# Scattering tokens right behind their index, and one copy per row tile, in a four-layer fp32 kernel

## The chip, the cores and the metric

The kernel runs on one core of a Trainium2 chip. The metric is the device time of one execution in microseconds (us), which here is that core's time. A TensorE clock that is given as 1.00 is the higher of its two levels (2.4 GHz), and 0.50 the lower (1.2 GHz).

## The reference, cut to what matters

Four stages follow each other, each with a layernorm ahead of it and a residual add behind it, on x of 4 batches x 512 tokens x 256 values in fp32:

```python
x = x + attention0(layernorm(x))   # 16 query heads on 8 key heads of 128, window of 128 tokens
x = x + moe(layernorm(x))          # 16 experts, the best 6 per token, and one shared expert
x = x + attention1(layernorm(x))   # 16 heads of 16, all 512 tokens see each other, bias
x = x + mlp(layernorm(x))          # ternary weights, 256 -> 1024 -> 256, gelu

# moe, for t = 2048 tokens
logits = xf @ gate_w.T; probs = softmax(logits)
routing_weights, selected = top_k(probs, 6)
combine[t, selected] += routing_weights
gate_up = einsum('th,eoh->teo', xf, w1); act = silu(gate) * up
moe_out = einsum('te,tei,ehi->th', combine, act, w2) + shared_expert(xf)
```

## The kernel before, in words

**Five queues, written by hand.** Each engine (TensorE = PE, VectorE = DVE, ScalarE = ACT, GpSimd = POOL, and SyncE = SP, which only issues transfers) has its own program, in which instructions run in the order written. Semaphores hold an instruction back until others have counted far enough; whatever stands behind a waiting instruction on its engine waits too. Nothing reorders the work: the order is that of loops over a step number and of small tables that say at which step something extra is done.

**The mixture of experts.** The 2048 tokens are 16 tiles of 128 rows, in two groups of 8 tiles. A *unit* is 128 rows times one expert: PE computes `gate_up`, ACT the silu, DVE the product (`gated`) and a low part (`split_act`), PE transposes and multiplies down. The PE loop counts k. Units k = 0 to 31 are the shared expert (two halves for each of 16 tiles). Units k = 32 to 157 are 126 *slots*: 128 gathered rows that belong to one expert, 63 slots for each group. All engines walk the same k, each a step or two apart.

**Routing.** For group 0, DVE makes top-k, ranks and the row index of each token and expert in steps k = 0 and 1 (`route`, `place_tokens`; the index is line 1180). POOL then *scatters*: 8 tiles x 6 experts = 48 indirect transfers (line 672) write normalised rows into the DRAM table `xs`. The slots read that table back in order: `load_rows(i)` (line 488) on SP, in a ring of 3 buffers (`XG_RING`), so the load of slot i waits for the turning of slot i-3 on PE (line 1841). The first load waits until all 48 scatters of its group have landed (line 484). Group 1 is indexed at k = 44 and scattered behind that. When all slots of a group have stored their outputs (`ys`, line 493), POOL *gathers* them with add, 24 transfers per batch (line 682).

**Weights in two parts.** fp32 products are made of a high and a low fp32r part. For each expert, ACT makes the high part (`high_weights`, at the steps of `HIGH_AT`) and either DVE (`LOW_AT`) or POOL (`LOW_BY_POOL`) the low part (`low_weights`: one instruction on 128x960, one on 64x256). `high_weights(n)` shares a scratch tile with n-2, so it waits for the low part of n-2. POOL has experts 0 to 3. Here n is the expert plus 2, for the two shared halves.

**POOL's order ahead of the scatter.** Low part of expert 0, layernorm of batch 2, low part of expert 1, then `rstd(3)` (line 572) and `rows_apply(3)` (line 650), which normalises the 4 tiles of batch 3, low parts of experts 2 and 3, and then all 96 scatters.

**SP's order in the slots.** SP's loop counts j. At each j it issues the load of slot j and the store of slot j-8. Late in it, the first heads of the next attention are already computed, at k = 133 to 139 (`HEADS_AT`). Their queries and keys go to DRAM in 12 copies of 256 KB (`keep_copies`, line 506: two tiles, queries and keys, three copies each) and come back stacked (`stack_pair`, line 518: two loads of 256 KB per pair of heads). The copies are issued six behind j = 112 and six behind j = 116, the first four pairs' stacks at j = 118 to 121. All of these use SP's one queue, in which transfers are issued in order.

Of the kernel before, what the change touches and what calls it, by code (L numbers as in the profile page):

```python
# [13 lines left out]
F32 = mybir.dt.float32  # L14
# [9 lines left out]
TT = SEQ // P  # L24
# [70 lines left out]
def build(nc, dram, out):  # L95
    with ExitStack() as ctx:
# [278 lines left out]
        LOW_BY_POOL = (0, 1, 2, 3)  # L375
        LOW_AT = {k + 1: e for k, e in HIGH_AT.items() if e not in LOW_BY_POOL}
# [6 lines left out]
        STACKS_AT = (118, 119, 120, 121)  # L383
# [31 lines left out]
        def _(sp):  # L415
# [78 lines left out]

            def keep_copies(b, tile):

                if b >= 1:
                    for s in range(STACK_RING):
                        sp.wait_ge(stacked[s], STACKED * (2 * (b - 1) + tile + 1))
                for which in range(2):  # L500
                    if b == 0:
                        sp.wait_ge(qk1_split, 2 * tile + which + 1)
                    else:
                        sp.wait_ge(raw_used, (raw_before(b) if tile else raw_before(b - 1) + 4) + which + 1)
                    for copy, part in enumerate(COPIES[which]):
                        sp.dma_start(copies[tile, which, :, copy * HD1:(copy + 1) * HD1, :],
                                     qk1[part][:, tile, which, :].bitcast(F32)).then_inc(copies_kept[tile], 16)

            def stack_pair(b, n):

                k = b * PAIRS + n
                if n % PAIRS_T == 0:
                    sp.wait_ge(copies_kept[n // PAIRS_T], KEPT_COPIES * (b + 1))
                if k >= STACK_RING:
                    sp.wait_ge(st_ready, (k - STACK_RING + 1) * 2 * TT)
                for which, dst in enumerate((qst, kst)):
                    h = n % PAIRS_T * 2
                    sp.dma_start(dst[:, n % STACK_RING, :].bitcast(F32),
                                 copies[n // PAIRS_T, which, h:h + 2].rearrange("h r f -> (h r) f")
                                 ).then_inc(stacked[n % STACK_RING], 16)  # L520

            sp.wait_ge(rows_kept, 2 * 16)
            for j in range(SLOTS + 8):
# [4 lines left out]
                if j == 112:  # L528
                    keep_copies(0, 0)
                if j == 116:  # L530
                    keep_copies(0, 1)
                if j in STACKS_AT:
                    stack_pair(0, STACKS_AT.index(j))
# [26 lines left out]
        def _(pool):  # L560
# [104 lines left out]
            def scatter(g):  # L665

                pool.wait_ge(index_ready, g + 1)
                if g == 0:
                    pool.wait_ge(xs_cleared, 2 * 16)
                for t in tiles_of(g):  # L670
                    for e in range(TOP_K):
                        nc.gpsimd.indirect_dma_start(  # L672
                            out=x_rows[g][:, :], out_offset=bass.IndirectOffsetOnAxis(ap=index[:, t, e:e + 1], axis=0),
                            in_=rows_in(t), in_offset=None).then_inc(scattered[g], 16)
# [22 lines left out]
            low_weights(SHARES + LOW_BY_POOL[1])  # L697
            rstd(3)
            rows_apply(3, range(TT))
            for e in LOW_BY_POOL[2:]:  # L700
                low_weights(SHARES + e)
            scatter(0)
            scatter(1)
# [125 lines left out]
        def _(dve):  # L829
            V = nc.vector  # L830

            def x_tile(b, t):
                return x_res[:, bass.ds(b * TT + t, 1), :].rearrange("p a d -> p (a d)")
# [388 lines left out]
            for k in range(UNITS + 2):  # L1222
                if k in LOW_AT:
                    low_weights(SHARES + LOW_AT[k])
                if k == 2:
                    dve.wait_ge(xn_ready, 2 * TT)
                    norm_stats(3, 3)
                if 0 <= k - LN1_AT < TT:
# [1063 lines left out]
```

## Time and profile before

| | us |
|---|---|
| median of 3 runs | 1392.41 (1391.89 to 1400.99) |
| the profiled execution | 1394.84 |
| its span, first to last instruction | 1393.1 |
| PE busy in the span | 1263.2 (91%) |
| DVE, ACT, POOL busy | 1056.2, 799.1, 767.4 |
| mean granted TensorE clock | 0.949 |

All times in what follows count from the start of the span. The first attention lasts to about 595 us, the mixture of experts from there to 1007, the second attention and the MLP to the end. Shares of the whole span tell little of a change that touches two short stretches; what decides is which wait ends last in the stretches 605 to 702 us (shared expert and scatter) and 934 to 990 us (last slots). Waits are put down to the engine and line that ended them.

### The profile page before, as it was taken

The numbers are of one execution on the slowest core, as the hardware profiler recorded it, in microseconds if no ns is written. First come the engines' busy times: TensorE is split into PE (matmuls) and PEld (weight loads), VectorE is DVE, ScalarE is ACT, GpSimd is POOL, SyncE is SP. The second block draws the span as 40 slices with busy tenths as digits, with TensorE's granted clock in tenths as the row PEclk, the third lists the DMA queues.
The fourth block names the chain that finished last, engine by engine and source line by source line (L and its number), as shares of the span: only waits on it lengthen the run. The fifth ranks groups of instructions, "written<-read, shape, count | busy, mean of one in ns | idle before, by whom it ended". The sixth has DMA issues, their size and how long they took to land.

```text
span 1393.1 us, 27612 instructions
## 1 busy us (share of the span) xinstructions
PE 1263.2 (91%) x7958; PEld 1017.4 (73%) x7958; DVE 1056.2 (76%) x3034; ACT 799.1 (57%) x2273; POOL 767.4 (55%) x906
## 2 busy tenths in 40 slices
PE   5799999999999999958789999996897689999998
PEld 3588988998899889757778899996743244444477
DVE  6889999999999999848667666663574568788455
ACT  3765565556555655536446666653454466766656
POOL 5766666665666566567705703776077574324121
PEclk9999999999999999978989999998967899999999
DMA  5299710000000000243236747968554565332001
GB/s 180 78 339 282 220 59 2 1 2 1 1 1 1 1 2 1 110 179 119 103 89 198 237 143 184 200 150 179 180 106 99 137 156 142 117 122 65 0 17 45
DMA packets 98930, 148.00 MB, mean 106 GB/s; under 512 B 10244, under 2 KB 76164, under 8 KB 98308
## 3 DMA queue, kind: packets, MB, share of 16 engines
q1 hardware_dynamic: 79604, 118.02, 27.3%
q0 software_dynamic: 19184, 28.23, 9.8%
q8 instruction: 72, 1.18, 0.4%
q14 instruction: 70, 0.57, 0.2%
HBM read 101.81 MB, written 75.15 MB: 127 GB/s over the span
## 4 chain that ended last, share of the span: by engine, by line
PE 52%; DVE 15%; POOL 14%; issue 5%; DMA 3%; ACT 3%; SPq 1%; DVEq 0%; POOLq 0%; ACTq 0%
PE ps L2037 4%; POOL xs L672 4%; PE ps L2076 4%; PE ps L1700 3%; PE ps L1787 3%; PE ps L1701 3%; PE ps L1702 3%; PE ps L1743 3%; PE ps L1874 3%; PE ps L1873 3%; PE ps L1875 3%; POOL rope L613 2%; PE ps L1913 2%; PE ps L2166 2%; PE ps L1841 2%
## 5 line engine op out<-in xcount | busy, mean ns | idle before, releaser
L1263 DVE TENSOR_REDUCE nm<-ps 128x1 f32<-128x512 f32 x256 | 166.1, 684 | 82.0 <-PE ps L2037 81.5
L682 POOL DMA_INDIRECT x_res<-ys,index x96 | 149.2, 1554 | 121.6 <-DMA ys<-y_out 88.0
L1620 ACT ACTIVATE pT<-ps 128x512 f32<-128x512 f32 x256 | 143.2, 599 | 85.9 <-PE ps L2050 84.2
L1083 DVE SCALAR_TENSOR_TENSOR act_in<-ps,w_col,sg 128x176 f32<-128x176 f32 x252 | 72.5, 329 | 82.5 <-ACT sg L1527 82.0
L1700 PE MATMUL ps<-wqkv_lo,xnT_hi 128*128 128x512 f32 x256 | 126.7, 495 | 7.9 <-DVE xnT_lo L888 3.3
L613 POOL TENSOR_TENSOR rope<-rope 128x384 f32<-128x384 f32 x128 | 132.5, 1035 | 0.0
L1787 PE MATMUL ps<-qkT 128*128 128x128 f32 x896 | 122.0, 277 | 0.1
L2037 PE MATMUL ps<-kst,qst 64*128 64x512 f32 x256 | 108.0, 498 | 13.9 <-DMA kst<-copies 11.5
L609 POOL TENSOR_TENSOR msq<-ssum,eps_sum 128x3 f32<-128x3 f32 x128 | 25.0, 195 | 172.5 <-DVE ssum L985 172.5
L2050 PE MATMUL ps<-qsm,kst 64*128 64x512 f32 x256 | 113.3, 500 | 6.1 <-ACT pT L1620 5.7
L611 POOL TENSOR_TENSOR rms<-msq,minus_half 128x3 f32<-128x3 f32 x128 | 110.3, 862 | 10.0
L1442 ACT ACTIVATE rope<-ps 128x384 f32<-128x384 f32 x128 | 62.7, 490 | 86.5 <-PE ps L1702 84.9
L1787 PEld LDWEIGHTS ps<-qkT 128*128 128x128 f32 x896 | 110.9, 193 | 0.9 <-issue 0.4
L1427 ACT ACTIVATE probT<-ps 128x256 f32<-128x256 f32 x128 | 49.1, 384 | 106.6 <-PE ps L1816 80.5
L2037 PEld LDWEIGHTS ps<-kst,qst 64*128 64x128 f32 x256 | 45.4, 204 | 87.5 <-DVE nm L1263 44.4
L672 POOL DMA_INDIRECT xs<-late_rows,index x72 | 72.4, 1006 | 65.3 <-DVE index L1180 43.7
L1475 ACT ACTIVATE yT<-ps,nmax 128x128 f32<-128x128 f32 x256 | 92.5, 374 | 25.0 <-DVE nmax L965 24.6
L1527 ACT ACTIVATE sg<-ps 128x176 f32<-128x176 f32 x158 | 50.2, 317 | 94.9 <-PE ps L1875 94.6
L949 DVE TENSOR_TENSOR yT<-yT,rsums 128x256 f32<-128x256 f32 x112 | 102.2, 913 | 2.6
L1701 PE MATMUL ps<-wqkv_hi,xnT_lo 128*128 128x512 f32 x256 | 103.3, 404 | 0.0
L1702 PE MATMUL ps<-wqkv_hi,xnT_hi 128*128 128x512 f32 x256 | 103.0, 402 | 0.0
L1743 PE MATMUL ps<-parted,v 128*128 128x256 f32 x384 | 99.3, 381 | 2.0 <-POOL parted L599 1.6
(283 smaller groups left out, 4186.7 us busy)
## 6 DMA issues: line engine op xcount, KB each, us to landing
xs<-in_c_zero SPq DMA_DIRECT2D x2, 8568.0 KB, 83.3
yT<-xs SPq DMA_DIRECT2D x126, 136.0 KB
ys<-y_out SPq DMA_DIRECT2D x126, 128.0 KB
w_raw<-in_wexp SPq DMA_DIRECT2D x1, 10944.0 KB, 38.0
wex<-w_raw SPq DMA_DIRECT2D x16, 608.0 KB, 8.5
copies<-qk_hi SPq DMA_DIRECT2D x32, 256.0 KB
qst<-copies SPq DMA_DIRECT2D x32, 256.0 KB, 2.8
kst<-copies SPq DMA_DIRECT2D x32, 256.0 KB, 3.6
```

Of the source, the lines that this page charges most:

```text
L613: nc.gpsimd.tensor_tensor(rope1[:, s, :], rope1[:, s, :], rope2[:, s, :], ALU.add).then_inc(rotated, 1)
L672: nc.gpsimd.indirect_dma_start(out=x_rows[g][:, :], out_offset=bass.IndirectOffsetOnAxis(ap=index[:, t, e:e + 1], axis=0), in_=rows_in(t), ...
L682: nc.gpsimd.indirect_dma_start(out=x_res[:, t, :], out_offset=None, in_=y_rows[GROUP_OF[b]][:, :], in_offset=bass.IndirectOffsetOnAxis(ap= ...
L1263: V.tensor_reduce(nm1[:, n % 2, t, col:col + 1], ps[:, 1 + s1_slot(p), :], AX.X, ALU.max, negate=True).then_inc(s1_max, 1)
L1620: A(pT1[:, u % 2, 2 * (m % 2) + h, c, :], ps[:, 4 + e % 2, :], ACT.Exp, scale=SCALE1).then_inc(p1_ready, 1)
L1700: MM(out, left[0], right[1], start=first, stop=False, skip_group_check=True)
L1701: MM(out, left[1], right[0], start=False, stop=False, skip_group_check=True)
L1702: return MM(out, left[0], right[0], start=False, stop=last, skip_group_check=True)
L1743: ins = MM(ps[:, 6, 0:2 * P], v0[:, (m if part else m - GROUPS) % V_RING, :], parted[:, r, part].rearrange("p h f -> p (h f)"), start=part ...
L1787: ins = MM(bank[:, h, part, :], qkT[:, m % K_RING, h, :], qkT[:, (m if part else m - GROUPS) % K_RING, 2, :], start=not alone(m) and h == ...
L2037: MM(ps[:, 1 + s1_slot(p), :], qst[rows, n % STACK_RING, t * P:(t + 1) * P], kst[rows, n % STACK_RING, :], start=True, stop=True).then_inc ...
L2050: MM(ps[:, 4 + e % 2, :], kst[rows, m % STACK_RING, c * P:(c + 1) * P], qsm[rows, m % 2, :], start=True, stop=True).then_inc(st_ready, 1)
```

## The change

Three things are moved; no instruction computes anything else than before.

1. POOL's scatter of group 0 stands directly behind the low part of expert 1. The first two tiles (12 transfers) go first, then `rstd(3)`, then the other 36 and group 1.
2. To make room, DVE takes the low parts of experts 2 and 3 (at its steps k = 2 and 3) and the normalising of batch 3 (4 instructions at k = 8).
3. SP issues the 12 copies one per step at j = 108 to 119, instead of 6 and 6, and the first 8 stack loads one per step at j = 120 to 127, instead of two per step at 118 to 121.

```diff
--- before.py
+++ after.py
@@ -372,15 +372,15 @@
                     {0: 34, 1: 36, 2: 38, 3: 40, 4: 42, 5: 44, 6: 46, 7: 48, 8: 50})
         RANKS_AT = (0, 41)
         HIGH_AT = {1: 3, **{3 + 2 * n: 4 + n for n in range(EXPERTS - 4)}}
-        LOW_BY_POOL = (0, 1, 2, 3)
-        LOW_AT = {k + 1: e for k, e in HIGH_AT.items() if e not in LOW_BY_POOL}
+        LOW_BY_POOL = (0, 1)
+        LOW_AT = {k + 1: e for k, e in {**{k: e for k, e in HIGH_AT.items() if e >= 4}, 1: 2, 2: 3}.items()}
         NEXT_AT = lambda b: 4 if b == 0 else 1
         TURN_AT = lambda b: ((5, 2), (5, 6)) if b == 0 else ((3, 6), (4, 0))
         AHEAD_AT = lambda b: ((6, 3), (7, 1)) if b == 0 else ((4, 5), (5, 3))
         TURN1_AT = LN1_AT + 6
         HEADS_AT = (133, 135, 137, 139)
         VALUES_AT = (151, 153)
-        STACKS_AT = (118, 119, 120, 121)
+        COPIES_AT, STACKS_AT = 108, 120
 
         def s1_slot(p):
 
@@ -492,32 +492,36 @@
                 sp.wait_ge(y_kept, i + 1)
                 sp.dma_start(y_rows[group_at(i)][rows_at(i), :], y_out[:, i % Y_RING, :]).then_inc(y_stored[i % Y_RING], 16)
 
+            def keep_copy(tile, which, copy):
+
+                sp.dma_start(copies[tile, which, :, copy * HD1:(copy + 1) * HD1, :],
+                             qk1[COPIES[which][copy]][:, tile, which, :].bitcast(F32)).then_inc(copies_kept[tile], 16)
+
             def keep_copies(b, tile):
 
-                if b >= 1:
-                    for s in range(STACK_RING):
-                        sp.wait_ge(stacked[s], STACKED * (2 * (b - 1) + tile + 1))
+                for s in range(STACK_RING):
+                    sp.wait_ge(stacked[s], STACKED * (2 * (b - 1) + tile + 1))
                 for which in range(2):
-                    if b == 0:
-                        sp.wait_ge(qk1_split, 2 * tile + which + 1)
-                    else:
-                        sp.wait_ge(raw_used, (raw_before(b) if tile else raw_before(b - 1) + 4) + which + 1)
-                    for copy, part in enumerate(COPIES[which]):
-                        sp.dma_start(copies[tile, which, :, copy * HD1:(copy + 1) * HD1, :],
-                                     qk1[part][:, tile, which, :].bitcast(F32)).then_inc(copies_kept[tile], 16)
+                    sp.wait_ge(raw_used, (raw_before(b) if tile else raw_before(b - 1) + 4) + which + 1)
+                    for copy in range(3):
+                        keep_copy(tile, which, copy)
+
+            def stack_half(b, n, which):
+
+                k = b * PAIRS + n
+                if which == 0 and n % PAIRS_T == 0:
+                    sp.wait_ge(copies_kept[n // PAIRS_T], KEPT_COPIES * (b + 1))
+                if which == 0 and k >= STACK_RING:
+                    sp.wait_ge(st_ready, (k - STACK_RING + 1) * 2 * TT)
+                h = n % PAIRS_T * 2
+                sp.dma_start((qst, kst)[which][:, n % STACK_RING, :].bitcast(F32),
+                             copies[n // PAIRS_T, which, h:h + 2].rearrange("h r f -> (h r) f")
+                             ).then_inc(stacked[n % STACK_RING], 16)
 
             def stack_pair(b, n):
 
-                k = b * PAIRS + n
-                if n % PAIRS_T == 0:
-                    sp.wait_ge(copies_kept[n // PAIRS_T], KEPT_COPIES * (b + 1))
-                if k >= STACK_RING:
-                    sp.wait_ge(st_ready, (k - STACK_RING + 1) * 2 * TT)
-                for which, dst in enumerate((qst, kst)):
-                    h = n % PAIRS_T * 2
-                    sp.dma_start(dst[:, n % STACK_RING, :].bitcast(F32),
-                                 copies[n // PAIRS_T, which, h:h + 2].rearrange("h r f -> (h r) f")
-                                 ).then_inc(stacked[n % STACK_RING], 16)
+                for which in range(2):
+                    stack_half(b, n, which)
 
             sp.wait_ge(rows_kept, 2 * 16)
             for j in range(SLOTS + 8):
@@ -525,12 +529,13 @@
                     load_rows(j)
                 if j >= 8:
                     store_y(j - 8)
-                if j == 112:
-                    keep_copies(0, 0)
-                if j == 116:
-                    keep_copies(0, 1)
-                if j in STACKS_AT:
-                    stack_pair(0, STACKS_AT.index(j))
+                if COPIES_AT <= j < COPIES_AT + 12:
+                    n = (j - COPIES_AT) // 3
+                    if (j - COPIES_AT) % 3 == 0:
+                        sp.wait_ge(qk1_split, n + 1)
+                    keep_copy(n // 2, n % 2, (j - COPIES_AT) % 3)
+                if STACKS_AT <= j < STACKS_AT + 2 * STACK_RING:
+                    stack_half(0, (j - STACKS_AT) // 2, (j - STACKS_AT) % 2)
                 if j == SLOTS - 60:
                     sp.wait_ge(y_used, SHARED_UNITS)
                     sp.dma_start(wqk1[1][:].rearrange("p c f -> p (c f)").bitcast(F32), heads_raw[:, 0:2 * KT * D]).then_inc(wqk1_loaded, 16)
@@ -662,12 +667,12 @@
                                         ).then_inc(w_split_p, 1)
                 pool.wait_ge(w_split_p, 2 * LOW_BY_POOL.index(n - SHARES) + 2)
 
-            def scatter(g):
+            def scatter(g, tiles):
 
                 pool.wait_ge(index_ready, g + 1)
                 if g == 0:
                     pool.wait_ge(xs_cleared, 2 * 16)
-                for t in tiles_of(g):
+                for t in tiles:
                     for e in range(TOP_K):
                         nc.gpsimd.indirect_dma_start(
                             out=x_rows[g][:, :], out_offset=bass.IndirectOffsetOnAxis(ap=index[:, t, e:e + 1], axis=0),
@@ -695,12 +700,10 @@
             rstd(2)
             rows_apply(2, range(TT))
             low_weights(SHARES + LOW_BY_POOL[1])
+            scatter(0, range(0, 2))
             rstd(3)
-            rows_apply(3, range(TT))
-            for e in LOW_BY_POOL[2:]:
-                low_weights(SHARES + e)
-            scatter(0)
-            scatter(1)
+            scatter(0, range(2, GT))
+            scatter(1, range(GT, NTILES))
             pool.wait_ge(y_added, BATCHES * TT)
             for s in range(Y_RING):
                 pool.wait_ge(y_stored[s], 16 * stores_of(0, s))
@@ -1225,6 +1228,12 @@
                 if k == 2:
                     dve.wait_ge(xn_ready, 2 * TT)
                     norm_stats(3, 3)
+                if k == 8:
+                    dve.wait_ge(ln_rstd, 4)
+                    dve.wait_ge(xn_ready, 3 * TT)
+                    for t in range(TT):
+                        V.tensor_scalar(rows_in(3 * TT + t)[:, 0:D], x_tile(3, t), bn_mvs[norm_slot(3)][:, t, 0:1],
+                                        ln_rss[norm_slot(3)][:, t:t + 1], ALU.subtract, ALU.mult).then_inc(xn_ready, 1)
                 if 0 <= k - LN1_AT < TT:
                     if k == LN1_AT:
                         for t in range(TT):
```

POOL from the low part of expert 1 on, as the program is written. Before (`ln_rs` is `rstd`, `late_rows` a normalised tile, `wex` an expert's weights):

```order
L661 TENSOR_TENSOR wex<-wex,w_t 64x256 [waits w_split_p]
L572 TENSOR_TENSOR ln_rs<-ln_ve,minus_half 128x4 [waits ln_var,w_split_p]
L650 TENSOR_SCALAR late_rows<-x_res,bn_mv,ln_rs 128x256 [waits ln_rstd]
L650 TENSOR_SCALAR late_rows<-x_res,bn_mv,ln_rs 128x256 x3
L658 TENSOR_TENSOR wex<-wex 128x960 [waits w_high]
L661 TENSOR_TENSOR wex<-wex,w_t 64x256 [waits w_split_p]
L658 TENSOR_TENSOR wex<-wex 128x960 [waits w_high,w_split_p]
L661 TENSOR_TENSOR wex<-wex,w_t 64x256 [waits w_split_p]
L672 DMA xs<-xn,index 8064x272 [waits xs_cleared,index_ready,w_split_p]
L672 DMA xs<-xn,index 8064x272 x23
L672 DMA xs<-late_rows,index 8064x272 x24
```

and now (the same lines stand 5 further down in the file):

```order
L666 TENSOR_TENSOR wex<-wex,w_t 64x256 [waits w_split_p]
L677 DMA xs<-xn,index 8064x272 [waits xs_cleared,index_ready,w_split_p]
L677 DMA xs<-xn,index 8064x272 x11
L577 TENSOR_TENSOR ln_rs<-ln_ve,minus_half 128x4 [waits ln_var]
L677 DMA xs<-xn,index 8064x272 [waits xs_cleared,index_ready]
L677 DMA xs<-xn,index 8064x272 x11
L677 DMA xs<-late_rows,index 8064x272 x24
```

Nine instructions have gone from ahead of the scatter, and one of them, `rstd(3)`, stands inside it.

DVE behind the index, from step k = 2. Before:

```order
L1180 TENSOR_SCALAR index<-places 128x64 [waits placed]
L1081 TENSOR_TENSOR act_in<-ps,sg 128x176 [waits silu_ready]
L1081 TENSOR_TENSOR act_in<-ps,sg 128x48
L1090 TENSOR_TENSOR xnT_lo<-ps,xnT_hi 128x256 [waits act_high]
L839 BN_STATS bn_st<-x_res 128x6 [waits xn_ready]
```

and now (3 lines further down; the instructions of step 8 stand behind the "..." of many rows that are as before):

```order
L1183 TENSOR_SCALAR index<-places 128x64 [waits placed]
L1084 TENSOR_TENSOR act_in<-ps,sg 128x176 [waits silu_ready]
L1084 TENSOR_TENSOR act_in<-ps,sg 128x48
L1093 TENSOR_TENSOR xnT_lo<-ps,xnT_hi 128x256 [waits act_high]
L1020 TENSOR_TENSOR wex<-wex 128x960 [waits w_high]
L1021 TENSOR_TENSOR wex<-wex,w_t 64x256
L842 BN_STATS bn_st<-x_res 128x6 [waits xn_ready]
...
L1235 TENSOR_SCALAR late_rows<-x_res,bn_mv,ln_rs 128x256 [waits xn_ready,ln_rstd]
L1235 TENSOR_SCALAR late_rows<-x_res,bn_mv,ln_rs 128x256 x3
```

The low part of expert 2 stands behind the index, so the index is not put off; that of expert 3 follows one step later.

SP where the copies begin. Before, at j = 112:

```order
L488 DMA yT<-xs 128x272 [waits w_picked,row_turned]
L493 DMA ys<-y_out 128x256 [waits y_kept]
L506 DMA copies<-qk_hi 8x16x512 [waits qk1_split]
L506 DMA copies<-qk_hi 8x16x512
L506 DMA copies<-qk_lo 8x16x512
L506 DMA copies<-qk_hi 8x16x512 [waits qk1_split]
L506 DMA copies<-qk_lo 8x16x512
L506 DMA copies<-qk_hi 8x16x512
L488 DMA yT<-xs 128x272 [waits w_picked,row_turned]
```

and now, from j = 108:

```order
L488 DMA yT<-xs 128x272 [waits w_picked,row_turned]
L493 DMA ys<-y_out 128x256 [waits y_kept]
L497 DMA copies<-qk_hi 8x16x512 [waits qk1_split]
L488 DMA yT<-xs 128x272 [waits w_picked,row_turned]
L493 DMA ys<-y_out 128x256 [waits y_kept]
L497 DMA copies<-qk_hi 8x16x512
L488 DMA yT<-xs 128x272 [waits w_picked,row_turned]
L493 DMA ys<-y_out 128x256 [waits y_kept]
L497 DMA copies<-qk_lo 8x16x512
L488 DMA yT<-xs 128x272 [waits w_picked,row_turned]
```

A row load now stands behind one copy, where it stood behind six.

## Rows read from the trace of the kernel before

**Rows 1.** Waits, 610 to 702 us: engine line <- releaser: total us, times, longest.

```profile
DVE act_in L1081 <- ACT sg L1527: 20.1, 13, 10.6
PE ps L1913 <- DVE xnT_lo L1090: 14.8, 12, 9.4
...
PE ps L1841 <- DMA yT<-xs: 11.3, 1, 11.3
```

**Rows 2.** Timeline: start, us, instruction [idle before <-releaser]; at 628.68 DVE step 4, 640.72 step 8.

```profile
613.86 0.20 DVE L1180 TENSOR_SCALAR index<-places 128x64 int32<-128x64 f32 x1
...
628.68 1.20 DVE L1017 TENSOR_TENSOR wex<-wex 128x960 fp32r<-128x960 f32 x1
629.90 0.42 DVE L1018 TENSOR_TENSOR wex<-wex,w_t 64x256 fp32r<-64x256 f32 x1
...
640.72 1.15 DVE L1017 TENSOR_TENSOR wex<-wex 128x960 fp32r<-128x960 f32 x1
...
616.83 1.04 POOL L572 TENSOR_TENSOR ln_rs<-ln_ve,minus_half 128x4 f32<-128x4 f32 x1 [11.96 <-DVE ln_ve L846]
617.97 4.83 POOL L650 TENSOR_SCALAR late_rows<-x_res,bn_mv,ln_rs 128x256 f32<-128x256 f32 x4
...
629.17 1.72 POOL L672 DMA_INDIRECT xs<-xn,index  x1 [0.30 <-POOL wex L661]
...
625.87 1.00 ACT L1497 ACTIVATE wex<-wex 128x960 fp32r<-128x960 f32 x1 [10.14 <-POOL wex L661]
```

**Rows 3.** Windows, scatters (line 672): us, POOL busy (count), PEclk, DMA share, GB/s.

```profile
629.17:647.24 18.07, 14.42 (x12) 0.79 0.24 86
647.24:697.40 50.16, 39.49 (x36) 0.97 0.36 126
```

**Rows 4.** Timeline of POOL: one scatter of the usual length.

```profile
656.74 0.96 POOL L672 DMA_INDIRECT xs<-xn,index  x1 [0.30 <-issue]
```

**Rows 5.** Line 881, a normalising on DVE: ns min/median/max, first and last start.

```profile
L881 DVE TENSOR_SCALAR xn<-x_res,bn_mv,ln_rs x16: 401/404/668, 5.0 to 515.1; 128x256 f32<-128x256 f32 x16
```

**Rows 6.** The chain of waits, 690 to 703 us: start, us, what.

```profile
696.44 2.49 DMA xs<-late_rows,index
...
699.00 2.17 DMA yT<-xs
...
701.22 0.69 PE ps L1841 x2
```

**Rows 7.** Windows: us, PE PEld DVE ACT POOL busy (count), PEclk, DMA share, GB/s.

```profile
700.00:705.00 5.00, 3.78 (x16) 3.71 (x17) 1.39 (x8) 0.61 (x2) 0.00 (x0) 0.50 0.41 110
```

**Rows 8.** Timeline of SP: loads and copies; start, us in issue.

```profile
934.47 0.32 SPq L488 DMA_DIRECT2D yT<-xs  x1
...
946.75 1.33 SPq L506 DMA_DIRECT2D copies<-qk_hi  x2
...
954.77 1.71 SPq L488 DMA_DIRECT2D yT<-xs  x1
```

**Rows 9.** Timeline of PE: the turning of slots 109, 110, 113 and 120.

```profile
944.80 0.38 PE L1841 MATMUL ps<-ident,yT 128*128 128x128 f32 x2
946.80 0.38 PE L1841 MATMUL ps<-ident,yT 128*128 128x128 f32 x2
...
965.55 0.69 PE L1841 MATMUL ps<-ident,yT 128*128 128x128 f32 x2 [10.89 <-DMA yT<-xs]
...
985.98 0.38 PE L1841 MATMUL ps<-ident,yT 128*128 128x128 f32 x2
```

**Rows 10.** DMA queues, 946.7 to 966 us: SP's queue; packets, MB, share of 16 engines.

```profile
q1 hardware_dynamic: 1883, 2.58, 45.2%
```

**Rows 11.** The same for 980 to 990 us.

```profile
q1 hardware_dynamic: 2576, 3.39, 95.5%
```

**Rows 12.** Timeline of POOL: the 16th and the 24th gather of batch 1.

```profile
946.68 1.55 POOL L682 DMA_INDIRECT x_res<-ys,index  x1 [0.30 <-issue]
...
965.94 1.55 POOL L682 DMA_INDIRECT x_res<-ys,index  x1 [1.85 <-DMA x_res<-ys,index]
```

## The prediction, written before the changed kernel was run

> **What bounds the kernel now.** PE is busy for nine tenths of the span, so I looked for the places where it is not. The table of waits for the shared expert's stretch came first [rows 1]: PE stands 9.4 us once for DVE in the middle of it, and 11.3 us at its end for the first slot's rows. The timeline says what lies behind both [rows 2]. The index is there at 614.06 (613.86 + 0.20), and POOL is idle, waiting for batch 3's statistics until 616.83. Then it normalises batch 3, does two low parts, and only at 629.17 starts to scatter: 15.1 us after the index. In the same queue ACT waits 10.14 us, until 625.87, for the low part of expert 2; DVE and PE stand behind ACT. That is the 9.4 us. The chain of waits then runs through all 48 scatters (68.2 us, 629.17 to 697.40 [rows 3]), the landing of the last, 2.5 us, the load of slot 0, 2.2 us, and PE goes on at 701.22 [rows 6]. So the second wait is the scatter's, and PE, which was ready at 701.22 - 11.3 = 689.9, is the earlier one.
>
> The second place is the last slots. SP's timeline shows six copies from 946.75 and the next row load only at 954.77 [rows 8]; the other six follow four slots later. PE turns slot 110 at 946.80 and slot 113 only at 965.55, after 10.89 us of idleness [rows 9]. One slot takes 2.0 us (944.80 to 946.80), so slot 120 would be turned at 946.80 + 10 x 2.0 = 966.8; it is turned at 985.98. 19.2 us are lost there. That is the most the third part of the change can bring.
>
> **Part 1, the scatter.** It starts when the index is there, at about 614.3 instead of 629.17, since POOL is idle then and the low part of expert 2 stands behind the index on DVE. The 48 transfers took 68.2 us. `rstd(3)` now lies among them: 1.04 and the usual 0.30 gap, 1.3 us. What DVE does beside them lengthens some: the one at 629.17 meets the low part of 628.68 and takes 1.72 instead of 0.96 [rows 2, 4]. In all, 48 take 53.9 us busy where 48 x 0.96 is 46.1, so 7.8 us of lengthening for 12 low parts and the routing's tables, some 0.6 us each. Two more low parts now lie beside the scatter: 1.2 us. Four normalisings of 0.40 [rows 5] meet it too; each could cost nothing or its whole length, 0 to 1.6 us; I take nothing, as the nearest row, the low part, costs well under half its own length, and keep 1.6 for the range. End: 614.3 + 68.2 + 1.3 + 1.2 = 685.0, against 697.4. The landing and the load behind it stay. Gain 12.4 us; I say 12, bounds 10 and 17 (the upper one if no scatter is lengthened, and PE is then the later).
>
> The Trainium skill speaks of this in SBUF — State Buffer, in its part on the shared port pair: a DVE instruction in a two-port mode, which `tensor_scalar` can enter, shuts GpSimd out for its whole length, while `tensor_tensor` takes only the read side, which is inferred not to disturb descriptor writing. By that the normalisings would cost all their 1.6 us and the low parts nothing, an estimate of 0.4 us more than mine; the row with 1.72 beside a `tensor_tensor` speaks against its second half.
>
> **Is PE ready by then?** ACT no longer waits for POOL. DVE pays two low parts (1.20 + 0.42 each [rows 2], 3.2 us) in steps 2 and 3. It reached step 4 at 628.68; without the 10.6 us in which it waited for ACT [rows 1] and with the 3.2 us it gets there at about 621.3, 7.4 us sooner. The normalisings add 1.6 at step 8. PE is done with the shared expert at about 689.9 - 7.4 + 1.6 = 684.1, and the first slot's rows are there at 701.22 - 12.4 = 688.8. PE still waits, some 5 us: the scatter remains what ends last, and DVE's added 4.8 us are covered by that wait. If that cover were gone they would cost up to 4.8 us. One new wait: DVE's step 8 needs `rstd(3)`, which POOL reaches after 12 scatters of 1.5 us [rows 3], at about 614.3 + 18.1 + 1.3 = 633.7. DVE came to step 8 at 640.72 [rows 2] and, 7.4 sooner, gets there at 633.3. A tie, 0 to 3 us, and inside the same cover. Behind DVE there stand `gated` and with it PE. Batch 3's rows themselves are turned only from k = 22 on.
>
> TensorE ran at half clock from 700 to 705 [rows 7], behind the long wait. With a wait of 5 us that may or may not go; 2 us at most, which I leave to the range.
>
> **Part 2, the copies.** Nothing is removed: the same 12 copies of 256 KB, the same eight stack loads, in the same queue. They start at j = 108, whose load is issued at 934.47 [rows 8], so 12.3 us sooner, while rows are still being loaded in time. What decides is how much the queue moves. With batch 1's gathers beside it, it moved 2.58 MB in 19.3 us [rows 10], 134 GB/s, though six copies were queued in it; without gathers 342 GB/s [rows 11]. A step with a copy moves 136 + 128 + 256 KB = 0.53 MB: 4.0 us at 134 GB/s, twice what PE needs. The gathers are the other half of this. Contended, the last eight took 19.3 us (946.68 to 965.94 [rows 12]), 2.4 us each; in the new order 14 remain from 935.5 on, so they go on to about 969 and their landings to about 972. Until then SP's queue moves 37.5 us x 134 GB/s = 5.0 MB. Slot 120's row has 12 x 0.53 + 0.14 = 6.5 MB ahead of it and in it; the other 1.5 MB take 4.4 us at 342 GB/s. With a load's 2 us it is there at about 978.5. Against 985.98: gain 7.5 us. Bounds: no gain (the burst's own rate holds to the end: 6.5 MB / 134 GB/s = 48.5 us, 983, gain 3, and a few us lost to the stack loads that come later) and 19.2 us (all hidden). I take 7.5, since the rate with copies in the queue is measured and the bytes are the same.
>
> The Trainium skill, DMA: Bandwidth & Descriptors, on queues and rings, says that each of the 16 engines takes turns between the queues that have work, packet by packet. If SP's queue so gets half of the engines' time beside the gathers, that is by the same rows 0.5 x 342 = 171 GB/s, slot 120 is there at about 974.5 and the gain is 11.5; the row with 45.2% of the time and 134 GB/s is what I go by.
>
> The stacks of the first pair of heads are issued two steps later than now, 4 us; PE needs them behind the last slot, 20 us on. Behind the slots everything (gathers of batches 2 and 3, second attention, MLP) waits for PE or for the last stored slot, so it moves along unchanged.
>
> **Sum.** 12 + 7.5 = 19.5 us. Against the profiled execution's 1394.84 that is 1375.3; its span is 1393.1. The median of the runs is 2.4 us lower, 1392.41, and from there I get 1373.
>
> **The rivals.**
> - *The copies spread bring nothing.* The queue is full either way, and a starved row load costs the same in small pieces as in two large ones. For it: 4.0 us per step beside the gathers. Against: 12.3 us of queue time ahead of the old burst are used, and in the old order SP stood still between the bursts. Gain 12 to 13.5, time 1380. Chance 0.17.
> - *The copies vanish wholly.* If the queue takes more than 0.53 MB / 2.0 us = 265 GB/s. Against: the rate under gathers. 12 + 17, time 1363. Chance 0.12.
> - *Slower: rows starve behind the copies.* The place is j = 108 to 119. The new order puts all 12 copies beside the gathers, where 4 to 8 were. With part 1's 12 us in hand the kernel turns slower if slot 120 comes after 998, so when a step costs over 5.3 us, or SP's queue moves under 100 GB/s; slower by 14 us from 82 GB/s on. Measured with copies in it: 134. Time then 1396 to 1408. Chance 0.04, half of it beyond 1%.
> - *The scatter's place is not what ends the wait*: `rstd(3)` between the scatters makes DVE and PE the later ones, or the weights of the last experts come late. DVE would have to lose 5 us more than worked out. Part 1 brings 6, time 1379. Chance 0.07.
> - *My forecast*: both parts about as worked out, a gain of 14 to 26. Chance 0.60.
>
> **The numbers.** 1% is 13.9 us, about what can be told here from no change. The forecast and the wholly hidden copies lie beyond it, and a part of the two middle cases: faster 0.76, within 1% 0.21, slower 0.03. The range reaches from the hidden copies to a gain of 9.5: 1362 to 1383.
>
> **What the new profile would show.** First scatter at 614 to 615, three engines without the 10 us wait behind it; `rstd(3)` between the 12th and 13th; PE's wait for the first rows 3 to 7 us instead of 11.3, ended by the load, at 688 to 690. In the last slots no wait of 10 us, but several of 1 to 2 us on row loads, and slot 120 some 7 us less behind. Wrong would be: PE's first slot later than 692; a wait of DVE for `ln_rs` over 3 us; SP's queue above 180 or below 110 GB/s while copies and gathers run; or a new wait of PE on the stacks.

## The result and the profile after

The changed kernel took **1380.24 us** (median of 1377.69, 1380.24 and 1385.37) against 1392.41 before: ratio 0.9893, 95% interval 0.9866 to 0.992. In the last of the experiments' rounds, over six runs, it took 1381.75 us against 1396.74 of the kernel before beside it: ratio 0.9903, interval 0.9879 to 0.9927. The profiled execution took 1380.24 us, with a span of 1378.5, 14.6 less than the one before. Forecast were 1373, a range of 1362 to 1383, and 19.5 us of gain. The time is in the range, and is just what the rival had by which the spread copies bring nothing (1380); the profile shows that it came about in another way.

**The scatter.** Timeline of POOL after the change, and the chain of waits behind it (start, us, what):

```profile
614.42 1.90 POOL L677 DMA_INDIRECT xs<-xn,index  x1 [10.08 <-issue]
...
632.43 1.56 POOL L577 TENSOR_TENSOR ln_rs<-ln_ve,minus_half 128x4 f32<-128x4 f32 x1
...
684.34 0.96 POOL L677 DMA_INDIRECT xs<-late_rows,index  x1 [0.30 <-issue]
```

```profile
684.34 2.49 DMA xs<-late_rows,index
...
686.90 2.14 DMA yT<-xs
689.05 0.04 issue
689.09 0.69 PE ps L1850 x2
```

The first transfer starts at 614.42 instead of 629.17; slot 0 is turned at 689.09 instead of 701.22 [rows 2, 6]. That is 12.1 us. From 614.42 to the end of the last transfer (685.30) are 70.9 us; I had worked out 68.2 + 1.3 + 1.2 = 70.7. The table of waits from 600 to 700 shows the same from PE's side: the 11.3 us [rows 1] have become 6.2.

```profile
PE ps L1850 <- DMA yT<-xs: 6.2, 1, 6.2
```

**A row that I had not foreseen.** Timeline of DVE, then of POOL, of the changed kernel, at slot 90 (`w_pick` is the small product by which DVE takes a slot's weights out of the row; `low_heads` on POOL makes the low parts of the second attention's weights):

```profile
885.84 4.20 DVE L1069 CUSTOM_DVE_ANT_0 w_pick<-yT,one_hot 128x16 f32<-128x16 f32 x1
```

```profile
885.81 2.97 POOL L715 TENSOR_TENSOR wqk_lo<-wqk_lo,wqk_hi 128x1024 fp32r<-128x1024 f32 x1
888.16 1.84 POOL L715 TENSOR_TENSOR wv_lo<-wv_lo,wv_hi 128x512 fp32r<-128x512 f32 x1
```

An instruction that takes 0.16 us at other slots takes 4.20 here and ends at 890.04, just where POOL's pair ends (890.00). No idle time stands in the row: the wait is inside its length, so it is in no table of waits and DVE counts as busy. In the kernel before the same three lay a little otherwise; the timelines of DVE and POOL there:

```profile
900.40 0.86 DVE L1066 CUSTOM_DVE_ANT_0 w_pick<-yT,one_hot 128x16 f32<-128x16 f32 x1
```

```profile
898.84 2.39 POOL L712 TENSOR_TENSOR wqk_lo<-wqk_lo,wqk_hi 128x1024 fp32r<-128x1024 f32 x1
901.20 1.30 POOL L712 TENSOR_TENSOR wv_lo<-wv_lo,wv_hi 128x512 fp32r<-128x512 f32 x1
```

`w_pick` came late in the first of the two and waited 0.7 us for its end. Now it comes 0.03 us behind POOL's start. The lead at the `w_pick`s falls from 12.4 us at slot 90 to 9.3 at slot 91 and 8.1 at slot 94. Slot 0's lead of 12.1 us has become 8.2 by slot 108, whose row load is issued at 926.23 instead of 934.47 [rows 8].

**The last slots.** SP's timeline, slots 111 and 112 (load, store, copy of each), the share of SP's queue from 926 to 946 us, and PE's turnings of slots 112 to 114, 117 and 120:

```profile
939.25 1.93 SPq L488 DMA_DIRECT2D yT<-xs  x1
941.22 1.28 SPq L493 DMA_DIRECT2D ys<-y_out  x1
942.54 1.01 SPq L497 DMA_DIRECT2D copies<-qk_lo  x1
943.66 0.92 SPq L488 DMA_DIRECT2D yT<-xs  x1
...
968.13 0.41 SPq L488 DMA_DIRECT2D yT<-xs  x1
```

```profile
q1 hardware_dynamic: 2097, 2.53, 44.6%
```

```profile
946.24 0.53 PE L1850 MATMUL ps<-ident,yT 128*128 128x128 f32 x2 [1.67 <-DMA yT<-xs]
951.03 0.44 PE L1850 MATMUL ps<-ident,yT 128*128 128x128 f32 x2 [0.18 <-DMA yT<-xs]
955.77 0.44 PE L1850 MATMUL ps<-ident,yT 128*128 128x128 f32 x2 [1.09 <-DMA yT<-xs]
...
966.78 0.44 PE L1850 MATMUL ps<-ident,yT 128*128 128x128 f32 x2 [0.55 <-DMA yT<-xs]
...
974.18 0.38 PE L1850 MATMUL ps<-ident,yT 128*128 128x128 f32 x2
```

The wait of 10.89 us [rows 9] is gone and six short ones have come, 0.2 to 1.7 us each and 4.7 in all. The step shown costs 4.4 us (939.25 to 943.66), the twelve from slot 108 to 120 3.5 on average, and the queue moves 2.53 MB in 20 us, 126 GB/s. Slot 120's load (968.13) is issued 41.9 us behind slot 108's, before 46.3. Slot 120 is turned at 974.18 instead of 985.98. Of these 11.8 us, 8.2 are part 1's, so part 2 brought **3.6 us**, where 7.5 were forecast.

Behind the slots the lead grows from 11.8 to 14.6 us by the end. TensorE ran at half of its 2.4 GHz for much of 1000 to 1100 us in both kernels, not at the same instants; mean granted clock of 1040 to 1100: 0.77 before, 0.84 now. In the second profile of the changed kernel (`after_again` below) the lead grew by 1.4 instead, from 12.3 to 13.7, with a mean granted clock of 0.78 there. I count it as no effect of the change, and the median gain of 12.2 us, where the profiled pair has 14.6, says the same.

### The profile page after: what moved, and what is told of

The parts are those of the page before. It is cut to its first block, busy times and chain, and to the rows that moved or that the text cites. A ratio compares the mean times of both kernels' runs of the same rounds, so it can differ in the third digit from the quotient of the medians.

```text
span 1378.5 us, 27612 instructions
## 1 busy us (share of the span) xinstructions
PE 1264.4 (92%) x7958; PEld 1018.0 (74%) x7958; DVE 1064.2 (77%) x3042; ACT 801.1 (58%) x2273; POOL 758.6 (55%) x898
## 4 chain that ended last, share of the span: by engine, by line
PE 50%; DVE 15%; POOL 13%; issue 6%; DMA 3%; ACT 3%; SPq 1%; DVEq 0%; ACTq 0%; POOLq 0%
PE ps L2046 4%; POOL xs L677 4%; PE ps L2085 4%; PE ps L1709 3%; PE ps L1710 3%; PE ps L1711 3%; PE ps L1796 3%; PE ps L1882 3%; PE ps L1883 3%; PE ps L1884 3%; POOL rope L618 2%; PE ps L1752 2%; PE ps L1922 2%; DVE ssum L988 2%; PE ps L1850 2%
## 5 line engine op out<-in xcount | busy, mean ns | idle before, releaser
L2046 PE MATMUL ps<-kst,qst 64*128 64x512 f32 x256 | 107.8, 496 | 13.7 <-DMA kst<-copies 11.0
L1436 ACT ACTIVATE probT<-ps 128x256 f32<-128x256 f32 x128 | 49.4, 386 | 106.9 <-PE ps L1825 80.7
```

The source lines that it names most:

```text
L2046: MM(ps[:, 1 + s1_slot(p), :], qst[rows, n % STACK_RING, t * P:(t + 1) * P], kst[rows, n % STACK_RING, :], start=True, stop=True).then_inc ...
```

## Experiments

Each change is against the changed kernel unless said otherwise. "Slots 108 to 120" is the time between the issues of their row loads on SP; "lead" is the time by which a kernel's profiled execution is ahead of the one before. The runs of the kernel before beside them had medians of 1395.5 to 1396.7 us, so ratios are what compares. The edits are shown with their operands shortened.

**Each part by itself.** `part1` has the kernel before with the scatter, batch 3's normalising and LOW_BY_POOL of the change; `part2` has only the copies and stacks.

> The scatter and batch 3's normalising as in the changed kernel; copies and stacks as before, in two bursts of six. My theory (each part brings its own gain, and what was seen beside them belongs to part 1): first scatter at 614.4, slot 0 turned at about 689 (12.2 us sooner), one w_pick of DVE of 3 to 4.5 us between 880 and 895 if it stands beside a low part of the second attention's weights on POOL, and the ten-us wait before slot 113 is back. Time 1392.4 - 12.2 + 4.2 = 1384, range 1380 to 1387. Rival, the 4.2 us are made by part 2's early copies or by chance: no instruction of DVE over 1 us in that stretch, time 1380. Rival, the gain of part 1 is given back in the last slots, as six copies meet more gathers there: 1389 and more.

> Copies one a slot from j = 108 and the stacks one a slot from j = 120; scatter and normalising as before. My theory (the queue beside the gathers is the limit, and the spread buys 3.5 to 4.4 us, as between slots 108 and 120 or 125 of the two traces): slot 0 at 701 as before, slots 108 to 120 take 42 us instead of 46.3, time 1388.5, range 1386 to 1391. Rival, part 2 brings its 7.5 us as forecast and the rest was lost to something else in the full change: 38.8 us for slots 108 to 120, time 1385. Rival, it brings nothing by itself: 46 us, time 1392.

Part 1: 1387.27 us, ratio 0.9936 (0.991 to 0.9961), 8.9 us (8.4 were expected). Slot 0 is picked at 689.33, slots 108 to 120 take 45.7 us. Its DVE row shows that the collision is its own:

```profile
885.85 3.86 DVE L1064 CUSTOM_DVE_ANT_0 w_pick<-yT,one_hot 128x16 f32<-128x16 f32 x1
```

Part 2: 1391.47 us over ten runs, ratio 0.9963 (0.9944 to 0.9982), 5.2 us; slots 108 to 120 in 44.9 us, only 1.4 less than before, and `w_pick` as before (0.87 at 899.95). The 42 us expected for these slots were missed, while the time gained 5.2 us where 3.9 were expected; why the profile shows less than the times is open. Less 0.64% and 0.37% make 1.01%, and the changed kernel gave 1.07% and 0.97%: within intervals of 0.2 to 0.3% each, the parts add.

**The long w_pick, in pieces.** `heads256`:

```diff
-  tensor_tensor(w[1], w[1], w[0], ALU.subtract).then_inc(wc_split, 1)
+  for c in range(0, width, 256):
+      ins = tensor_tensor(w[1][c:c+256], w[1][c:c+256], w[0][c:c+256], ALU.subtract)
+  ins.then_inc(wc_split, 1)
```

> The changed kernel, with the low parts of the second attention's weights (POOL's low_heads, one instruction of 1024 columns and one of 512 per partition row of wqk and wv) in pieces of 256 columns; the semaphore is raised by the last. My theory (a tensor_tensor of POOL and DVE's w_pick, both with two inputs in SBUF, shut each other out, and DVE's 4.20 us at 885.84 are the rest of POOL's two instructions): w_pick waits for one piece at most, 0.2 to 0.9 us; the shift of the row loads stays at 12 us past slot 96 instead of falling to 8.3, time 4 us under the changed kernel's, about 1376.5. Rival, the 4.2 us are w_pick's wait for something else (its rows' landing, or a gather), seen as length: an instruction of about 4 us stays, time 1380. Rival, the port is handed over only when POOL has nothing in a row: DVE is still held for the sum of the pieces, 3 to 4 us, time 1380.

1379.85 us, ratio 0.9872 (0.9841 to 0.9902). My theory, a wait for one instruction only, fell; the timelines of DVE and POOL show it:

```profile
886.52 4.49 DVE L1073 CUSTOM_DVE_ANT_0 w_pick<-yT,one_hot 128x16 f32<-128x16 f32 x1
```

```profile
886.26 3.37 POOL L718 TENSOR_TENSOR wqk_lo<-wqk_lo,wqk_hi 128x256 fp32r<-128x256 f32 x4
889.04 1.93 POOL L718 TENSOR_TENSOR wv_lo<-wv_lo,wv_hi 128x256 fp32r<-128x256 f32 x2
```

`w_pick` is held through all six pieces (to 891.0; they end at 890.97). As the pieces stand back to back, cutting them does not shorten the wait. The third theory on record was right here.

**The pieces apart.** `heads_paced` is `heads256` with one line more, ahead of each piece:

```diff
+  pool.wait_ge(w_picked, after + n)   # after = 91 for wqk, 95 for wv
```

> The changed kernel with low_heads in pieces of 256 columns, and each piece waits for the next w_pick of DVE to be done (w_picked of 91 to 96), so one piece of 0.5 to 0.9 us lies between two w_picks, which are 2.05 us apart, and POOL stands still between the pieces. Theory now (DVE's two-input instruction is not let in before POOL has come to the end of a row of two-input instructions): no w_pick over 0.5 us, shift of the slots stays at 13 us against the kernel before past slot 96, time 4 us under the changed kernel, 1376. Rival, the long w_pick has nothing to do with POOL's work: it stays at 4 us wherever the pieces lie, time 1380. Cost that could take the gain back: POOL is done with the pieces at about 897 instead of 890; its next work comes at 901.7, so nothing.

```profile
886.48 0.73 POOL L719 TENSOR_TENSOR wqk_lo<-wqk_lo,wqk_hi 128x256 fp32r<-128x256 f32 x1 [1.30 <-DVE w_col L1073]
```

No `w_pick` there is over 0.18 us, and the lead at the `w_pick`s of slots 90, 91 and 94 is 14.1, 14.2 and 14.2 us, where the changed kernel's is 12.4, 9.3 and 8.1. So the loss is removed where it arose. The total does not show it: 1378.73 us, ratio 0.9897 (0.9875 to 0.9919), five runs from 1371.19 (the profiled one) to 1382.72. The same pieces unpaced, with the collision in place, had 0.9872.

**The same work with one input.** `heads_one_input`:

```diff
-  tensor_tensor(w[1], w[1], w[0], ALU.subtract)
+  tensor_scalar(w[1], w[1], 0.0, None, ALU.mult)
```

> The changed kernel with low_heads as an instruction of one input: the same 1024 and 512 columns per row, multiplied by zero instead of the high part subtracted, so the products with the low parts are left out of the second attention. Theory (it is the second SBUF input of POOL's instruction that keeps DVE's w_pick out): no w_pick over 0.6 us beside it, and the slots keep 12 to 13 us against the kernel before past slot 96, as with the pieces paced. Rival (any POOL instruction that starts just ahead of a w_pick holds it): w_pick takes as long as what POOL has in a row, 2 to 4 us. For the time of the whole: 1376 by the theory if the 4 us are kept to the end, 1379 if later stages give them back, as seems to have been with the pieces paced (1378.7).

```profile
884.60 0.85 DVE L1069 CUSTOM_DVE_ANT_0 w_pick<-yT,one_hot 128x16 f32<-128x16 f32 x1
...
886.76 0.40 DVE L1069 CUSTOM_DVE_ANT_0 w_pick<-yT,one_hot 128x16 f32<-128x16 f32 x1
```

```profile
883.75 3.42 POOL L715 TENSOR_SCALAR wqk_lo<-wqk_lo 128x1024 fp32r<-128x1024 f32 x1
886.53 2.09 POOL L715 TENSOR_SCALAR wv_lo<-wv_lo 128x512 fp32r<-128x512 f32 x1
```

POOL is busy even longer, and `w_pick` gets in after 0.85 us, a little over the 0.6 expected. It starts in the midst of the first instruction and ends (885.45) well before that does (887.17). The lead stays, 13.7 us at slot 90 and 13.8 at slot 94. Time 1376.5 us, ratio 0.9868 (0.9845 to 0.9891).

The two cases differ in phase too: this `w_pick` comes 0.85 us behind POOL's start, the long ones 0.03 to 0.5. But the next one comes 0.23 us behind the start of POOL's second instruction and takes only 0.40, and the changed kernel itself has a `w_pick` beside POOL's normalising, which also has one input of full size:

```profile
906.69 0.44 DVE L1069 CUSTOM_DVE_ANT_0 w_pick<-yT,one_hot 128x16 f32<-128x16 f32 x1
```

```profile
902.92 4.85 POOL L732 TENSOR_SCALAR xn<-x_res,bn_mv,ln_rs 128x256 f32<-128x256 f32 x4 [0.19 <-POOL ln_rs L577]
```

So it is not enough that POOL works: beside its instructions with one such input `w_pick` is lengthened to 0.85 us at most, beside those with two it is held to the end of one or of all. A test of both kinds at the same phase was not run.

The Trainium skill, SBUF — State Buffer, on who interferes with whom, says of the port pair that DVE and GpSimd share: a DVE instruction with two SBUF inputs contends with a GpSimd instruction that reads SBUF, whichever starts first has the pair for its whole instruction, and the other is fully blocked. The rows agree in the main: `w_pick` reads `yT` and `one_hot`, and it stands for 4.20 us. They differ in two things: it was held through several instructions in a row (4.49 us over six), and it was let in within one that reads one input (it took 0.85 us beside one of 3.42).

**The changed kernel again**, for the chance in all this:

> The changed kernel itself, beside the same runs of the kernel before, to have both on one chip with many runs. Expected by both theories: a ratio of 0.988 to 0.991. In this profile: w_pick of about 4 us between 880 and 895, as it does not hang on chance; slots 107 to 120 in 44 us. If the long w_pick were a matter of chance it would be missing here in some way, and the shift of the slots would stay at 12.

1381.75 us, ratio 0.9903 (0.9879 to 0.9927); `w_pick` 4.17 us at 886.34, slots 108 to 120 in 40.1 us. The collision came in all six profiles that have part 1 and the two POOL instructions as they were (3.75 to 4.20 us, those of the three runs below among them).

**Gathers held back.** `gathers_late` issues six of batch 1's gathers as before and holds the others:

```diff
-  gather(1)
+  gather(1, range(6))
   pool.wait_ge(y_used, UNITS - 15)
   ... memsets ...
+  pool.wait_ge(y_used, UNITS - 8)
+  gather(1, range(6, TOP_K * TT))
```

> The changed kernel, with the last ten of batch 1's sixteen gathers held until slot 117's product is done (y_used of UNITS - 8), where POOL otherwise stands idle for 37 us. My theory (the copies are slow because the gathers share the DMA engines with them: 134 GB/s beside them, 342 without): the steps j = 110 to 119 take 2 to 2.5 us instead of 4.2, slots 108 to 120 take 26 to 32 us instead of 41.9, time 1367 to 1372, unless the held gathers come out behind the last store and push batch 2's back (up to 3 us of it lost). Rival, each DMA on SP's queue costs its 1 to 2 us whatever else runs (ring or write latency of 256 KB to DRAM): 38 to 42 us stay, time 1380 or, with the gathers later, 1382.

A batch has 24 gathers, so eighteen are held, not the ten of the text above. Slots 108 to 120 take 32.2 us instead of 41.9, at the edge of the theory's 26 to 32, and the lead at slot 125, the last, is 22.3 us, where the changed kernel has 11.7. The mean time of an issue on SP in that stretch falls from 1.03 to 0.48 us. Yet the total is 1383.40 us, ratio 0.9912 (0.9885 to 0.9939): nothing gained. PE's row says where it went, first the changed kernel, then this one:

```profile
1037.39 1.09 PE L1970 MATMUL ps<-ident,xn 128*128 128x128 f32 x4 [3.72 <-POOL xn L732]
```

```profile
1037.44 1.09 PE L1972 MATMUL ps<-ident,xn 128*128 128x128 f32 x4 [14.75 <-POOL xn L732]
```

POOL's timeline behind it: 34 gathers of 1.85 us in a row from 968.61, the last at 1029.65, and only then the normalising that PE waits for. DVE's statistics had been ready at 1020.1.

```profile
1029.65 1.55 POOL L687 DMA_INDIRECT x_res<-ys,index  x1 [0.30 <-issue]
1030.65 1.64 POOL L577 TENSOR_TENSOR ln_rs<-ln_ve,minus_half 128x4 f32<-128x4 f32 x1
```

**Half of them held.** `gathers12` is the same with 12 in place of 6, so that 12 + 16 gathers end by 1018.

> The changed kernel with batch 1's 24 gathers in two halves of twelve, the second held until slot 117's product is done (y_used of UNITS - 8). Theory now (the slots gain 9 to 10 us once no gathers run beside the copies, and the kernel with eighteen held lost it again since POOL then had 18 + 16 gathers of 1.85 us ahead of the normalising that PE waits for at 1037): twelve held gathers start at about 968.6, 28 of them end at 1020.4, as DVE's statistics are ready at 1020; PE goes on at about 1026 instead of 1037.4. Slots 108 to 120 in 32 to 34 us. Time 1370, range 1367 to 1374. Rival, the end of the gathers is not what decides, the normalising waits for something that stands at 1031 either way: PE goes on at 1037, time 1380. Rival, the gain comes but later stages give it back (POOL's low parts and the rest of batch 2's and 3's gathers): PE at 1026, but the end at 1377 or later.

**1368.21 us, ratio 0.9816 (0.9792 to 0.9839)**: 12 us under the changed kernel, 27 under the one before. Slots 108 to 120 take 31.8 us without one wait of PE for rows. POOL ends its gathers at 1017.8 and waits for DVE; PE's row is below POOL's:

```profile
1018.72 1.05 POOL L577 TENSOR_TENSOR ln_rs<-ln_ve,minus_half 128x4 f32<-128x4 f32 x1 [0.87 <-DVE ln_ve L851]
```

```profile
1024.94 1.09 PE L1972 MATMUL ps<-ident,xn 128*128 128x128 f32 x4 [3.98 <-POOL xn L732]
```

**Both.** `heads_paced` and `gathers12` together:

> heads_paced and gathers12 in one kernel. Theory: the two gains stand in different places and add, 4 + 10, time 1366, range 1363 to 1370. Rival, with both, POOL's gathers end the wait again and only the larger is had: 1370 to 1372.

1368.35 us, ratio 0.9813 (0.9796 to 0.983). The two don't add. Ahead by 2.2 us at slot 107 against `gathers12`, it loses 2.9 us between slots 107 and 120 (36.2 against 33.3 between their `w_pick`s). POOL's gathers end at about 1018 in either. The rival on record, that only the larger gain is had (1370 to 1372), fits; why the slots there are slower I can't tell from these profiles, and the spread of single executions is of that size. So the total times do not show what the long `w_pick` costs: with it the held gathers gave 1368.21 us, without it 1368.35. `heads_one_input` was 5 us under the changed kernel in the same round, but with intervals that overlap, and `heads256`, which keeps the wait, had its ratio too (0.9868 and 0.9872).

**Small copies.** `quarter` leaves three quarters of each copy's bytes out at j = 108 to 119 and fills their place with other data at j = 40 to 51, so it computes on other values. The cut of the copy:

```diff
-  dma_start(copies[tile, which, :, rows, :],   qk1[...][:, tile, which, :])
+  dma_start(copies[tile, which, 0:2, rows, :], qk1[...][0:P // 4, tile, which, :])
```

> The changed kernel with the twelve copies of batch 0 a quarter of the size, 64 KB instead of 256, in the same number and at the same places; the other three quarters of their target are filled from other data at j = 40 to 51, so the second attention of batch 0 computes on values that are not its own. Gathers are where they were. Theory (bytes through the shared DMA engines are the price): a step moves 0.33 instead of 0.53 MB, 2.5 us at 134 GB/s, and slots 108 to 120 take 30 to 33 us instead of 41.9. Rival (each DMA costs a fixed time beside the gathers, since its packets wait in turn with theirs): the same three DMAs a step, 40 to 42 us. In between, both.

Slots 108 to 120 take 33.0 us, with the gathers where they were, so the count of transfers beside the gathers is not the price; their bytes are. The profile has 3.85 MB of SP's queue in these 33.0 us, 117 GB/s. That is no measure of the queue's limit, though: PE waited 3.6 us in all for rows, and with no such wait, in the three runs with gathers held, the same slots take 31.8 to 33.5 us. The mean issue falls to 0.48 us, as with the gathers held, so the long issues on SP (up to 2.4 us) are the sign of a full queue and not a price of their own. One execution, 1370.69 us.

## Right and wrong, by the prediction's own steps

- **Part 1, the scatter: right.** Measured, with the forecast in brackets: start 614.4 (614.3), 70.9 us (70.7), landing and load unchanged, gain 12.1 (12.4). The scatter that met the four normalisings, at 634.20, took 1.16 us instead of 0.96, so my nothing was nearer than their whole length of 1.6; those that a low part of DVE lengthened took 1.2 to 1.9.
- **PE ready: right in kind.** It waited 6.2 us for the rows (5). DVE had two low parts more and was let into step 8 after 0.51 us for `ln_rs` (a tie, 0 to 3, was forecast). The normalisings cost it 1.41 us in all (1.6). All of it lay under PE's wait. The half clock behind the wait did not go: the granted clock was 0.50 from 688 to 693, as it was from 700 to 705 before.
- **"Behind the slots everything moves along unchanged", and the same for the slots in between: wrong.** The 12 us were to be carried from slot 0 to the last slots. POOL's work moves with its own queue and DVE's with PE's, and the phase between them changed: DVE's `w_pick` fell in with the start of POOL's pair. 3.9 us were lost by slot 108, of which the length of the `w_pick` is 3.3 (4.20 against 0.86). That term is missing from the sum, and I had looked for POOL against DVE only beside the scatter.
- **Part 2, the rate beside the gathers: right, the gain: mis-sized.** A step was to take 4.0 us; between slots 107 and 116 the `w_pick`s are 34.1 us apart, 3.8 a slot. The queue moved 126 GB/s where I took 134. From the issue of slot 108's load to slot 120's row being there I had 44.0 us (934.47 to 978.5); it is 926.23 to 968.13 + 2.1, which is 44.0. That these agree is luck in part: I had 5.0 MB moved in 37.5 us beside the gathers and the rest at 342 GB/s. The gathers' transfers were nearly over at 961, after 34.8 us and 4.4 MB, and from there to 970.2 the queue moved 1.9 MB in 9.2 us, 205 GB/s. What failed is the subtraction: I held the landing of slot 120's row against the *turning* of slot 120 before, 985.98. Its row had been there at 980.76 + 2.2 = 982.9; PE was 3 us behind it then. Like against like gives 4.4 us, and at the turning 3.6.

The load of slot 120 in the kernel before, in SP's timeline:

```profile
980.76 0.38 SPq L488 DMA_DIRECT2D yT<-xs  x1
```

- **The bound of 19.2 us for part 2: mis-sized.** "One slot takes 2.0 us" was read from one pair of turnings. With twelve gathers held PE waits for no rows, and slots 110 to 120 are turned from 937.00 to 961.57: 24.6 us for ten slots where I had 20. Against the 39.2 us of the kernel before (946.80 to 985.98) that leaves 14.6 us to be had.
- **That the gathers bound the queue: right, and worth more than I took from it.** I treated them as given. With twelve held, 14.5 us are had between slots 107 and 120, so all that was there: slot 120 is picked at 960.91 instead of 985.42, slot 107 at 927.56 instead of 937.54.
- **The rate of 171 GB/s and the gain of 11.5, by equal turns of the queues: not borne out.** The Trainium skill, DMA: Bandwidth & Descriptors, on queues, rings and completion order, has each engine take turns between the queues with work. The shares of time, 44.6% and 49.4% for SP's queue and the gathers, come near that, but within its share SP's queue moved less than without gathers: 126 / 0.446 = 283 GB/s, against 3.39 MB / 10 us / 0.955 = 355 [rows 11]. Those were mostly stack loads, though, where these are copies, loads and stores.
- **The sum:** 12.1 - 3.9 + 3.6 = 11.8 us, against 19.5 forecast; the median gained 12.2. That is where the slots stand in the profile. That the total holds the 3.9 us is not shown, as `both` was no faster than `gathers12`.

## What to carry to other kernels

When work is moved by ten microseconds, list for each engine what it will now stand beside, and look above all for instructions of DVE and POOL with two inputs in SBUF (the on-chip buffer) each; read their lengths against the usual, since such a wait is in no table of waits. A gain at one point is the difference of two like events, a landing against a landing. And when a queue is full because of another engine's transfers, ask first whether those can wait: here an idle stretch of 37 us on POOL took twelve of them, but not eighteen, as the next stage's work stands behind them in the same queue. And the time of a slot without waits is read over many slots, not from one pair.

## What the runs showed of the hardware

- `w_pick`, two SBUF inputs, 0.16 us alone: 3.75 to 4.49 us behind POOL's `tensor_tensor`s that start just ahead of it, held until the last of up to six in a row; 0.85 us within a `tensor_scalar` of the same size; 0.86 us in the kernel before and 0.87 in `part2`, where it came late in the first of the pair and was let in at the boundary. Why it was let in there and not between later pieces is open; the phase at which it came is the one difference that these profiles show.
- SP's issues stretch from 0.32 to 0.59 us to as much as 2.4 when its queue is full beside gathers; with a quarter of the copies' bytes (`quarter`) or with eighteen gathers held (`gathers_late`) the mean falls from 1.03 us to 0.48.
